# A preLN transformer layer on eight cores: transposes by DMA, rotated PSUM banks, another order ahead of the heads

### What is the reference?

```python
# x: (4, 2048, 2048); 16 heads of 128, latent width 512, FFN width 6144
def _layernorm(x): return (x - mean) / sqrt(var + 1e-5)

def attn(x):
    lat = rmsnorm(x @ wkv_a_w.T, norm_w)
    k, v = split(lat @ wkv_b_w.T)
    q = x @ wq_w.T + wq_b
    # rope on the last 64 columns of each head of q and k, by head index (freqs[:H])
    scores = where(tril, q @ k.T / sqrt(128), -inf)
    return softmax(scores) @ v @ out_w.T + out_b

def ffn(x):      # gate_w, up_w, down_w rounded to float8_e4m3fn
    fuse = silu((x @ gate_w) * gate_scale) * ((x @ up_w) * up_scale)
    return (fuse @ down_w) * down_scale

x = x + attn(_layernorm(x))
x = x + ffn(_layernorm(x))
```

### What does the change do?

1. Each half head `ON[qb]` (128 x 512) is turned into `OT` by a DMA transpose issued on SyncE; the TensorE transposes ("O" jobs) and their ScalarE evictions are gone.
2. Tiles 12 to 15 of the first LayerNorm and all 8 of the second are turned by DMA transposes as well.
3. Seven tiles of the first LayerNorm are normalised on ScalarE, with a shift that GpSimd makes; the others stay on VectorE.
4. The banks of the output projection and of the gate and up strips are rotated; the down projection's first tile waits for 92, then 94 and 96 of the products, in place of 96 at once.
5. Ahead of the heads all engines have another, written-out order: whole latent blocks with K, V and Q jobs between them, tile 0 loaded in halves, first weights issued after the third tile's statistics, other load order. The plan of head 0 and the split of the first output tile differ too.

```diff
+NORM_ON_ACT = (8, 9, 10, 12, 13, 14, 15)
...
-    XOT = [[at("XOTa", 4096, BF16, o_wq + 4096), at("XOTb", 4096, BF16, o_vb0 + 8320)],
-           [at("XOTc", 4096, BF16, o_vb1), at("XOTd", 4096, BF16, o_vb1 + 8192)]]
+    XOT = [at("XOTa", 4096, BF16, o_wq + 4096), at("XOTb", 4096, BF16, o_vb0 + 8320)]
+    XOTL = at("XOTL", 8192, BF16, o_vb1)
...
     def out_bank(t, d):
-        return 6 + d % 2 if t == 0 else d
+        return (6, 7, 0, 1)[d] if t == 0 else (2 + d) % 4
+
+    def ffn_bank(f):
+        return 2 * ((f + 2) % 3)
...
     def sync_prog(e):
         def load_x(n):
             if n >= 4:
-                e.wait_ge(v_xh, n - 3)
+                e.wait_ge(*normalised(n - 4))
...
+        def turn_late(n):
+            e.wait_ge(*normalised(n))
+            e.dma_start_transpose(out=A(XOTL, (n - 12) * 128, [[8192, 128], [512, 16], [1, 128]]),
+                                  in_=XH[n - 12][:, :]).then_inc(d_late[n - 12], 16)
...
+        load_x(15)
+        turn_late(12)
+        turn_late(13)
+        turn_late(14)
+        turn_late(15)
...
+        def turn_heads(h, qb):
+            e.wait_ge(v_on, 4 * h + 2 * qb + 2)
+            e.dma_start_transpose(out=A(OT, h * 1024 + qb * 512, [[16384, 128], [128, 4], [1, 128]]),
+                                  in_=ON[qb][:, :]).then_inc(d_heads[qb], 16)
+
+        for h in range(14):
+            turn_heads(h, 0)
+            turn_heads(h, 1)
...
+            e.wait_ge(v_add, 4 * (t + 1))
+            e.dma_start(out=res_d.ap()[t * 128:(t + 1) * 128, :], in_=RES[t % 4][:, :]).then_inc(d_spill[t % 4], 16)
+            e.wait_ge(v_xh, 16 - len(NORM_ON_ACT) + t + 1)
+            e.dma_start_transpose(out=A(X2T, t * 128, [[16384, 128], [1024, 16], [1, 128]]),
+                                  in_=XH2[t % 2][:, :]).then_inc(d_turn[t % 2], 16)
+            if t < 4:
+                e.wait_ge(d_spill[t % 4], 16)
+                load_res(t + 4)
...
+        def normalise(n):
+            e.wait_ge(g_shift, normalised(n)[1])
+            if 4 <= n and n - 4 < 12:
+                e.wait_ge(t_t, count(("T", n - 4, 1)))
+            e.activation(XH[n % 4][:, :], X[n % 4][:, :], AFT.Identity, bias=SHIFT[:, n:n + 1],
+                         scale=RSTD[:, n:n + 1]).then_inc(s_xh, 1)
...
         transposes(0, XH[0])
         transposes(1, XH[1])
-        lat(0, 0, 0, 256)
-        lat(0, 1, 0, 256)
         transposes(2, XH[2])
-        lat(0, 2, 0, 256)
         transposes(3, XH[3])
...
+        rope_sum()
+        lat(0, 0)
         transposes(4, XH[0])
-        lat(0, 0, 256, 512)
+        lat(0, 1)
...
+        first(10)
+        lat(3, 0)
+        lat(3, 1)
+        lat(3, 2)
+        lat(3, 3)
+        broadcast(2)
         sumsq(3)
...
+        work(("P", 0, 0), 15, 1)
+        work(("P", 0, 1), 15, 1)
...
-                if d == 1:
-                    transposes(16 + t - 1, XH2[(t - 1) % 2])
...
             if f == 0:
+                for i in range(2):
+                    e.wait_ge(d_turn[i], 32)
+            if f == 1:
                 e.wait_ge(v_add, 32)
             if f == 2:
-                e.wait_ge(s_t, 48)
-            if f < 2:
-                e.wait_ge(s_t, 40)
+                for i in range(2):
+                    e.wait_ge(d_turn[i], 64)
...
-        e.wait_ge(v_fuse, 96)
+        e.wait_ge(v_fuse, 92)
         for m in range(32):
             db, t = divmod(m, 8)
+            if m == 4:
+                e.wait_ge(v_fuse, 96)
...
             for c in range(48):
+                if m == 0 and c == 46:
+                    e.wait_ge(v_fuse, 94)
```

More of the change, by code:

```diff
@@ L19 @@
 VW = 130
+STEPS_0 = [
+    "q16 K0:7",
+    "",
+    "",
+    "K1:6 K2:7",
+    "V0:6 K3:7",
+    "q16",
+    "",
+    "N:7",
+    "X:6 V1:7",
+    "Y:6",
+    "V2:7",
+    "V3:6",
+]
 STEPS_V = [
@@ L49 @@
     "",
-    "Y:6 O0:7",
+    "Y:6",
     "",
@@ L82, in head_plan @@
     at = 0
-    for s, line in enumerate((STEPS_V if h < 12 else STEPS_N) if h < 15 else []):
+    for s, line in enumerate(STEPS_0 if h == 0 else STEPS_V if h < 12 else STEPS_N if h < 15 else []):
         for word in line.split():
@@ L285, in build_nc @@
     d_dsc = sem("d_dsc")
+    d_first = [sem("d_first0"), sem("d_first1")]
+    d_late = [sem(f"d_late{i}") for i in range(4)]
+    d_heads = [sem("d_heads0"), sem("d_heads1")]
+    d_turn = [sem("d_turn0"), sem("d_turn1")]
     d_wkva = [sem(f"d_wkva{i}") for i in range(4)]
@@ L300, in build_nc @@
     v_xh = sem("v_xh")
+    s_xh = sem("s_xh")
+    g_shift = sem("g_shift")
+    g_minus = sem("g_minus")
     v_eps = sem("v_eps")
@@ L348, in build_nc @@
     t_d = sem("t_d")
-    ENDED = {"T": t_t, "Q": t_q, "K": t_k, "N": t_n, "X": t_x, "Y": t_y, "V": t_v, "O": t_o, "P": t_p}
-    EVICTED = {"T": s_t, "Q": v_q, "K": s_k, "N": v_n, "X": v_x, "Y": v_y, "V": v_v, "O": s_o, "P": v_add}
+    ENDED = {"T": t_t, "Q": t_q, "K": t_k, "N": t_n, "X": t_x, "Y": t_y, "V": t_v, "P": t_p}
+    EVICTED = {"T": s_t, "Q": v_q, "K": s_k, "N": v_n, "X": v_x, "Y": v_y, "V": v_v, "P": v_add}
     PLAN = [head_plan(h) for h in range(16)]
-    order = [(("T", n, half), 6 + half) for n in range(16) for half in range(2)]
+    order = [(("T", n, half), 6 + half) for n in range(12) for half in range(2)]
     order += first_plan()
@@ L380, in build_nc, with normalised, x_count @@
     PLANNED = [job for job, _ in first_plan()]
[L381 to L388, removed]
     def lat_bank(tb, dl):
         return dl if tb == 0 else dl % 2
+    def normalised(n):
+        act = [k for k in range(n + 1) if k in NORM_ON_ACT]
+        return (s_xh, len(act)) if n in NORM_ON_ACT else (v_xh, n + 1 - len(act))
+    def x_count(n):
+        return 16 * (n // 4 + (n % 4 > 0))
     def step(gs):
@@ L434, in sync_prog @@
         e.dma_start(out=M2s[0:64, :], in_=m2_d.ap()[:, :]).then_inc(d_const, 16)
+        load_x(2)
         load_wkva(0)
-        load_x(2)
+        load_x(3)
         load_wkva(1)
-        load_x(3)
+        load_x(4)
+        load_x(5)
         load_wkva(2)
-        load_x(4)
+        load_x(6)
+        load_x(7)
         load_wkva(3)
-        for n in range(5, 16):
-            load_x(n)
+        load_x(8)
+        load_x(9)
+        load_x(10)
+        load_x(11)
+        load_x(12)
+        load_x(13)
@@ L444, in sync_prog @@
+        load_x(14)
+        load_x(15)
[3 more added lines that the diff above has]
+        turn_late(15)
         e.wait_ge(v_latt, 16)
         e.dma_start(out=OUTB[:, :], in_=A(outb_d, 0, [[0, 128], [1, 2048]])).then_inc(d_outb, 16)
-        for t in range(8):
[L447 to L460, removed]
@@ new lines, in sync_prog @@
+        for h in range(14):
+            turn_heads(h, 0)
+            turn_heads(h, 1)
+        turn_heads(14, 0)
+        e.wait_ge(t_q, count(("Q", 15, 1)))
+        e.wait_ge(t_k, count(("K", 15, 3)))
+        load_res(0)
+        turn_heads(14, 1)
+        turn_heads(15, 0)
+        load_res(1)
+        turn_heads(15, 1)
+        e.wait_ge(t_av, 192)
+        load_res(2)
+        for qb in range(2):
+            e.wait_ge(d_heads[qb], 256)
+        load_res(3)
+        for t in range(8):
+            e.wait_ge(v_add, 4 * (t + 1))
+            e.dma_start(out=res_d.ap()[t * 128:(t + 1) * 128, :], in_=RES[t % 4][:, :]).then_inc(d_spill[t % 4], 16)
[5 more added lines that the diff above has]
+                load_res(t + 4)
@@ L502, in load_wd @@
                         in_=dn_d.ap()[db, :, k * 4096:(k + 1) * 4096]).then_inc(d_dn[db % 2], 16)
[L504 to L510, removed]
+        rstd(0)
+        rstd(1)
+        rstd(2)
+        first_weights(0)
+        first_weights(1)
+        rstd(3)
+        rstd(4)
+        rstd(5)
+        rstd(6)
+        rstd(7)
+        first_weights(2)
+        rstd(8)
+        rstd(9)
+        rstd(10)
+        rstd(11)
+        rstd(12)
+        rstd(13)
+        rstd(14)
+        rstd(15)
+        for h in range(1, 16):
+            if h == 1:
                 e.wait_ge(t_lat, 12)
@@ L560, in stats @@
         def stats(n):
-            e.wait_ge(d_x[n % 4], 16 * (n // 4 + 1))
+            if n > 0:
+                e.wait_ge(d_x[n % 4], x_count(n))
             for k in range(4):
+                if n == 0 and k % 2 == 0:
+                    e.wait_ge(d_first[k // 2], 16)
                 ins = e.bn_stats(BNS[n % 2][:, 6 * k:6 * k + 6], X[n % 4][:, k * 512:(k + 1) * 512])
@@ L652, in heads_out @@
             if bk == 0 and h > 0:
-                e.wait_ge(t_o, count(("O", h - 1, qb)))
+                e.wait_ge(d_heads[qb], 16 * h)
             for k in range(2):
@@ L657, in heads_out, with rope_squares, rope_weights, value_ones @@
             ins.then_inc(v_on, 1)
+        def rope_squares():
+            e.wait_ge(d_const, 48)
+            e.tensor_mul(C2Q[0:64, 0:16], C2s[0:64, :], C2s[0:64, :]).then_inc(v_c2, 1)
+            chain(e.memset(WROPE[0:64, 0:16], 1.0))
+        def rope_weights():
+            e.wait_ge(t_rope, 1)
```

(249 more changed lines are left out.)

91 lines of the change are left out of this document (43 added, 48 removed).

### What does the profiler show before the change?

One profiled execution on the slowest core, in us unless ns is written; L12 is line 12 of the kernel. 1 busy time (PEld: TensorE's weight loads), 2 busy tenths in 40 slices (PEclk: granted clock), 3 DMA queues, 4 the chain that ended last, 5 costly groups with the idle time before them and its releaser, 6 DMA issues.

```text
span 1628.2 us, 23216 instructions; the slowest of 8 cores (1626.8 to 1628.2 us)
## 1 busy us (share of the span) xinstructions
PE 1573.4 (97%) x8897; PEld 780.2 (48%) x9034; DVE 449.1 (28%) x1002; ACT 390.1 (24%) x529; POOL 87.4 (5%) x160
## 2 busy tenths in 40 slices
PE   4798999999999999999999999999999999999998
PEld 3543555555555444444444444444444444444444
DVE  5754444444455663110111111111111011111111
ACT  4543666666664111111111001111111000000000
POOL 0310010000000000000000000000000000000000
PEclk9999999999999999999999999999999999999999
DMA  9822454121137942535555664664353293939210
GB/s 300 249 48 42 72 75 70 31 34 24 28 56 127 220 120 104 50 28 47 45 45 47 54 51 39 52 49 42 33 46 26 18 113 51 108 70 117 66 54 28
DMA packets 33098, 117.14 MB, mean 72 GB/s; under 512 B 3744, under 2 KB 6112, under 8 KB 28128
## 3 DMA queue, kind: packets, MB, share of 16 engines
q0 software_dynamic: 17856, 58.73, 36.4%
q1 hardware_dynamic: 15136, 56.93, 10.9%
HBM read 233.08 MB, written 16.78 MB: 153 GB/s over the span
## 4 chain that ended last, share of the span: by engine, by line
PE 93%; DVE 2%; DMA 2%; issue 2%; ACT 1%; SPq 0%; DVEq 0%; POOL 0%; ACTq 0%; POOLq 0%
PE PS L1142 20%; PE PS L1122 20%; PE PS L1128 20%; PE PS L947 7%; PE PS L1104 6%; PE PS L1034 4%; PE PS L1010 4%; PE PS L956 3%; PE PS L966 3%; PE PS L911 2%; DMA X<-xq 2%; PE PS L892 1%; PE PS L991 1%; PE PS L975 1%; DVE BNSa L563 0%
## 5 line engine op out<-in xcount | busy, mean ns | idle before, releaser
L1122 PE MATMUL PS<-X2T,W 128*128 128x512 bf16 x1506 | 344.9, 379 | 2.6 <-DVE RES L701 1.1
L1128 PE MATMUL PS<-X2T,W 128*128 128x512 bf16 x1505 | 344.9, 379 | 1.6
L1122 PEld LDWEIGHTS PS<-X2T,W 128*128 128x128 fp8e4 x1536 | 150.1, 98 | 182.3 <-issue 1.5
L1128 PEld LDWEIGHTS PS<-X2T,W 128*128 128x128 fp8e4 x1536 | 150.3, 98 | 181.2
L755 DVE SCALAR_TENSOR_TENSOR FUSE<-PS,CF,SIL 128x512 bf16<-128x512 f32 x96 | 72.0, 750 | 589.9 <-PE PS L1128 581.3
L877 ACT ACTIVATE SIL<-PS,CF 128x512 bf16<-128x512 f32 x96 | 65.9, 687 | 584.7 <-PE PS L1122 584.7
L829 ACT ACTIVATE P<-PS,NEGB 128x1024 bf16<-128x1024 f32 x192 | 170.2, 900 | 81.5 <-PE PS L1010 74.1
L1142 PE MATMUL PS<-WDa,FUSE 128*128 128x512 fp8e4 x768 | 166.1, 379 | 1.2 <-DVE FUSE L755 1.2
L1142 PE MATMUL PS<-WDb,FUSE 128*128 128x512 fp8e4 x768 | 166.1, 379 | 0.0
L1142 PEld LDWEIGHTS PS<-WDa,FUSE 128*128 128x128 bf16 x768 | 75.0, 98 | 92.1 <-issue 1.6
L1142 PEld LDWEIGHTS PS<-WDb,FUSE 128*128 128x128 bf16 x768 | 75.2, 98 | 90.6
(11 more groups left out here) (130 smaller groups left out, 1050.9 us busy)
## 6 DMA issues: line engine op xcount, KB each, us to landing
W<-gu POOLq DMA_DIRECT2D x48, 512.0 KB, 10.2
X<-xq SPq DMA_DIRECT2D x8, 1024.0 KB, 15.1
X<-xo SPq DMA_DIRECT2D x8, 1024.0 KB, 8.5
WQ<-wq POOLq DMA_DIRECT2D x16, 512.0 KB, 6.7
WO<-wo POOLq DMA_DIRECT2D x16, 512.0 KB, 11.1
RES<-xq SPq DMA_DIRECT2D x8, 1024.0 KB, 13.5
res_scr<-RES SPq DMA_DIRECT2D x8, 1024.0 KB, 6.0
RB<-res_scr SPq DMA_DIRECT2D x32, 256.0 KB, 5.0
```

The source lines that it names most:

```text
L1122: mm = e.matmul(bank(2 * (f % 3)), W8[io % 4][:, c * 128:(c + 1) * 128], X2T[:, c * 1024 + qb * 512:c * 1024 + qb * 512 + 512], start=(c = ...
L1128: mm = e.matmul(bank(2 * (f % 3) + 1), W8[io % 4][:, 2048 + c * 128:2048 + (c + 1) * 128], X2T[:, c * 1024 + qb * 512:c * 1024 + qb * 512 ...
```

### How fast was the old version?

| what | before |
|---|---|
| median of 3 runs | 1630.77 us (1630.75 to 1630.99) |
| profiled execution, its own time | 1630.0 us |
| its span, slowest core (core 2) | 1628.2 us |
| spans of the 8 cores | 1626.8 to 1628.2 us |
| granted TensorE clock, per core | 0.995 to 0.997 |
| TensorE matmul busy (PE) | 1573.4 us, 97% |
| VectorE busy (DVE) | 449.1 us, 28% |
| ScalarE busy (ACT) | 390.1 us, 24% |
| GpSimd busy (POOL) | 87.4 us, 5% |
| share of PE in the chain that ended last | 93% |
| chain, transposes of the tiles (L892) | 1% |
| chain, loads of X | 2% |

### What was expected?

The prediction took TensorE, busy 97% of the span, as the bound: 17.7 us of transposes removed, plus 2 for rotated banks, plus 4 for reordering, less 1 for new waits, made 22.7 us won, so 1608 us, range 1598 to 1618.

### What happened to the run time?

Run time went down by 1.2%.

The kernel after takes 1611.67 us (median; 1611.03 to 1612.00 in the runs that are compared) against 1630.88 us before: ratio 0.9881, 95% interval 0.9859 to 0.9904, or 19.2 us less. The forecast was 1608 us, 1598 to 1618.

A forecast was written before the change was run, and what follows sets the result against it.

The forecast's parts named there:

- The new order wins 4 us, and four tiles 3.6: Ahead of the heads: reordering, gap-filling and tile 0 in halves win 4 us; DMA transposes of tiles 12 to 15, 3.6 us.
- 32 half heads are 7.0 us: In the heads: taking 32 half-head transposes off TensorE, 0.22 us each on the chain, wins 7.0 us.
- 1 us off for waits that the new turns bring: Deduction from the gain: waits caused by the new DMA transposes were expected to cost 1 us.
- The turned second LayerNorm gives 7.1 us, the rotated banks 2: Second LayerNorm's eight tiles off TensorE win 7.1 us; earlier first gate matmuls and down projection save 2 us of waits.
- The main doubt is the turn of the last X2T tile: Before the third gate strip: add, normalise and DMA transpose must fit within 13.8 us after the last output matmul, beside weight loads.
- turns take tens of us behind the loads: Rival, over output projection and late tiles: DMA transposes queue behind each other and loads, costing 24 + 20 us; slower, chance 0.05.

### Why the time came out where it did, and what the prediction had wrong

The forecast of 1608 us was right in direction and range (1611.67 us came), but it came so close by luck: two errors nearly cancel. The new order ahead of the heads brought 8.8 us more than forecast, the turned half heads 13.1 us less.

**The main cause.** The gain of 19.2 us is mostly the new order ahead of the heads. With that alone put back (order of all engines, every tile normalised on VectorE, tiles 12 to 15 transposed on TensorE, plan of head 0) the kernel took 1628.03 us, 16.4 more, and the whole difference is there when head 1 begins: 172.0 instead of 156.1 us in the mean of the eight cores. The turned second LayerNorm gives another 4.8 us (1616.50 us with it back on TensorE). The turned half heads cost 7.1 us: with these back on TensorE the kernel took 1604.58 us.

**"The new order wins 4 us, and four tiles 3.6."** This term was mis-sized: 7.6 us forecast, 16.4 measured. I read full DMA engines in 25 to 75 us as a bound on TensorE. They were not: with the DMA engines again 1.00 and 0.93 busy, TensorE idles 5.1 + 0.7 us there instead of 8.3 + 2.9. That whole latent blocks and early K, V and Q jobs fill the gap is argued from the order, not tried by itself. From 75 to 100 us it idles 0.2 instead of 2.4, and 2.2 instead of 6.3 in 100 to 150. The second thing I missed was at the start of head 0. Before, TensorE waited 1.43 us for NEGB and 1.36 us for the first exponentials, and then did 16 Q matmuls in 6.20 us instead of 3.45. With the plan of head 0 alone put back this cost 4.0 us. The order wins all this although its start is later: the first transposes begin at 16.7 to 18.4 us instead of 11.9 to 13.6, as tile 0 is normalised only behind the statistics of tile 1. Which of the other pieces (normalising on ScalarE, load order, order of the latent blocks) carries the remaining 12 us, 3.6 of them the tiles' transposes by their size, was not tried.

**"32 half heads are 7.0 us", and "1 us off for waits that the new turns bring".** These are the steps that failed: taking every slot at its full length, and next to nothing for the waits. Together they stood for 6.0 us won, and 7.1 were lost. From head 1 to head 14 the transposes' 6.2 us gave 2.6 (322.2 us before, 319.6 after, 322.1 with them back): one of the two slots of a head lay where TensorE would have waited for the squares of Q anyway. Then the turn of head 14's first half took 15.1 us against a median of 2.5, and the first output matmul waited 5.7 to 8.9 us for it. The prediction set 1 us for such waits and did not ask what is in flight when a turn is issued. Four cast weight loads are issued 2.9 us before it. With these loads held until the turn had landed, it took 3.5 to 4.4 us, the wait was gone and the time was 1606.04 us. With the residual load behind it held instead, the wait stayed at 7.5 us and the time at 1611.21. The turns also delay what follows them on SyncE. The load of residual tile 2 comes behind the gate and up weight loads and takes 31.85 us, and an output matmul waits up to 2.8 us for the add that needs it. With the half heads on TensorE it is issued 0.5 us ahead of them and lands in 4.9 and 6.6 us on the two cores read, and no core waits.

**The clock.** A wait costs more than its length. In the 6 us without TensorE work at 480 us the granted clock was 0.70 in the mean, in the next 14 us 0.88, and in the 11 us around the later wait of 2.8 us 0.84, so part of each at the lower of its two levels (1.2 and 2.4 GHz). The Trainium skill, "TensorE: Matmul & The Clock Gate", part 1, calls this a gate that activity opens. The traces agree: behind the wait of 8.0 us the first two output matmuls took 1.01 us instead of 0.43, and behind the two waits of 1.4 us at the start of head 0, close together, 16 Q matmuls took 6.20 us instead of 3.45.

**"The turned second LayerNorm gives 7.1 us, the rotated banks 2."** About right: 4.8 measured for the first (1616.50 us with it back on TensorE, 6.2 us in the mean of the cores' spans), and the two waits that the banks were to take (1.1 and 1.2 us) are gone. From the first gate matmul to the down projection it is 663.0 us instead of 665.3, of which 0.89 is the last tile's transposes and 1.2 the second wait. Where the turned heads do not disturb it (half heads back on TensorE), the output projection takes 121.1 us instead of 129.2, so that both parts together give 8.1 + 2.3 = 10.4 us against the 9.1 forecast.

**"The main doubt is the turn of the last X2T tile."** It was put in the wrong place. That turn was issued at 615.31 us, and the third gate strip started at 624.56 without a wait; from 583 to 625 us the DMA engines were 0.53 busy. The turns are late where casting loads have just been issued: 15.1 us at 471 us, and 30.2 us at 503, the last half head, which nothing read before the fifth output tile. The rival "turns take tens of us behind the loads" was half right, then: it happened, to the heads and not to these tiles, and where it happened on the path it cost 5.7 to 8.9 us, not the 44 that the rival was priced at.

**What adds up, and what does not.** The single steps back do not sum to the gain: 16.4 + 4.8 - 7.1 is 14.1 of 19.2 us. The stages do. They are taken from the first starts in the trace and are us in the mean of the eight cores; in the last three columns one part of the kernel after is put back.

| stage | before | after | old order ahead of the heads | half heads on TensorE | second LayerNorm on TensorE |
|---|---|---|---|---|---|
| to the first scores of head 1 | 171.6 | 156.1 | 172.0 | 155.9 | 155.8 |
| to the last scores of head 14 | 322.2 | 319.6 | 319.6 | 322.1 | 319.6 |
| to the first output matmul | 3.1 | 9.2 | 9.0 | 3.0 | 9.4 |
| to the first gate matmul | 129.3 | 121.5 | 121.5 | 121.1 | 126.9 |
| to the down projection | 665.3 | 663.1 | 663.1 | 663.1 | 664.0 |
| to the end | 336.2 | 335.9 | 335.9 | 335.9 | 335.8 |
| mean span | 1627.7 | 1605.2 | 1621.0 | 1601.1 | 1611.5 |

Each part changes its own stages and leaves the others. The mean core gains 22.5 us, near the forecast 22.7 by the same luck, but the metric is the slowest: the two new waits fall on the cores unevenly, their spans lie 8 us apart after and 1.4 before, and 19.2 us are left. In the means the parts sum to 15.8 + 6.2 - 4.2 = 17.8. With the tiles back on TensorE the stage to the first gate matmul and the one to the down projection are still 2.4 and 1.3 us shorter than before; that is where the banks and the split of the first output tile work, but no run puts them back. About 1 us stays open.

### What carries over to other kernels?

Moving work from the busiest engine to DMA is worth what its slots were worth: look for a wait just behind each slot before multiplying. Before a small transfer gets a reader on the critical path, list the large casting loads in flight at its issue; letting GpSimd wait for the turn before it issued its loads fixed the worst of it here, with one line. Look, too, at what stands behind the transfer on its queue. Engines full of transfers at the start don't mean that the order of the compute is settled, and the first steps behind a stage change deserve their own reading.

### What did the runs show of the hardware?

- A transpose by DMA of 128 x 512 bf16 takes 1.2 us to issue and lands after a median of 2.5 us; with 4 MB of casting loads issued 2.9 us ahead, after 12.8 to 16.0 us, and behind four gate and up weight loads after 27.4 to 30.2 us (eight cores). A turned tile of 128 x 2048 lands after 4.7 us (median) ahead of the heads, and after 11.2 and 7.4 us (medians of its two buffers) during the output projection.
- On SyncE such a tile's issue took 1.8 to 1.9 us where only a store of 1 MB had been issued some 3 us before, and 7.9 to 10.2 us where a load and a store of 1 MB each stood right ahead of it; with the half heads on TensorE the first of these turns took 22.8 us (core 0) and 24.0 us (core 2) to issue, 12 us behind the gate and up weight loads. What stood behind it on SyncE waited as long.
- The page's packets went from 33,098 to 75,607, those under 512 B from 3,744 to 46,128, for 10.5 MB more.
